# Both attentions of a ViT and Mamba tower with scores and value products in tiles of 32 rows by 32 columns

## The diff under test

- Scores: 24 matmuls of 32 rows by 32 columns (two heads for 32 tokens) in place of 8 of 96 rows. Each pair of heads is one tile of the array, and the three pairs write to banks 4, 5 and 6.
- Only two masked copies (even and odd heads, `hx` with `parity`) in place of six; no unmasked copy `qk` of them any more. The sums of magnitudes read the bank directly, and ScalarE's copies follow those sums in the first attention.
- No block diagonal: the masked scores go to `pm`, the transposed softmax stays in `pmT`. Value products: 48 matmuls of 32 rows by 32 columns in place of 12 of 128 rows; the four groups of 32 tokens write to banks 3 to 6, and one instruction reads all four.
- Second attention: maximum and subtraction per half of the heads, sums per half, value products per half; the residual matmul comes after the scores, the `neg` mask is added before them. GpSimd does nothing for the attentions but the biases and the roots.

```diff
-        hx = early[0:HALF, 0:2 * HH * T].rearrange("p (m h t) -> p m h t", m=2, h=HH)
-        pbd = early[:, 2 * HH * T:(2 * HH + HEADS) * T].rearrange("p (h t) -> p h t", h=HEADS)
+        hx = early[0:HALF, 0:4 * T].rearrange("p (m k t) -> p m k t", m=2, k=2)
+        parity = sb("parity", [P, 2])
...
-        B = [ctx.enter_context(nc.psum_tensor(f"bank{n}", [P, 512], F32)) for n in range(8)]
+        B = [ctx.enter_context(nc.psum_tensor(f"bank{n}", [P, 512], F32)) for n in range(3)]
+        mid = ctx.enter_context(nc.psum_tensor("mid", [P, 4 * 512], F32))
+        B += [mid[:, 512 * n:512 * (n + 1)] for n in range(4)]
+        B.append(ctx.enter_context(nc.psum_tensor("bank7", [P, 512], F32)))
+
+        quarters = mid[0:HALF, :].rearrange("p (g c) -> p g c", g=4)[:, :, 0:64].rearrange("p g (h i) -> p h g i", h=2)
+
+
+        def by_quarter(ap):
+            return ap.rearrange("p h (g i) -> p h g i", g=4)
+
+        def scores_of(m):
+            return mid[:, 512:].rearrange("q (p c) -> q p c", p=3)[:, :, 64 * m:64 * (m + 1)].rearrange(
+                "q p (k i) -> q p k i", k=2)
...
                 pe.wait_ge(qkv_in[n], 16)
-                keep_warm((3, 2)[n], B[5])
+                if n == 0:
+                    keep_warm(3, B[5])
+                else:
+                    for p in range(3):
+                        mm(B[4 + p][:, 0:4 * 32], ident, neg.unsqueeze(1).broadcast_to([P, 4, 32]), True, False)
...
-                residual(n)
                 if n == 0:
+                    residual(0)
                     keep_warm(3, B[5])
 
 
                 pe.wait_ge(other_ready, n + 1)
-                pe.wait_ge(hx_ready, (2, 5)[n])
-                for g in range(4):
-                    for m in range(2):
-                        a = 32 * g
-                        ins = mm(scores[a:a + 32, m * HH * 32:(m + 1) * HH * 32], qk[:, 1, m, a:a + 32],
-                                 hx[:, m, :, a:a + 32], n == 0, n == 0 or m == 1)
+                pe.wait_ge(hx_ready, n + 1)
+                for m in range(2):
+                    for p in range(3):
+                        r = slice(32 * p, 32 * p + 32)
+                        for g in range(4):
+                            a = slice(32 * g, 32 * g + 32)
+                            ins = mm(B[4 + p][a, 64 * m:64 * (m + 1)], other[r, m, a], hx[r, m, :, a],
+                                     n == 0, n == 0 or m == 1)
                 ins.then_inc(s_mm, 1)
                 if n == 0:
-                    pe.wait_ge(vx_ready, 1)
-
-                    mm(B[4][:, 0:HEADS * 32], ident, neg.unsqueeze(1).broadcast_to([P, HEADS, 32]), True, False)
-                    keep_warm(2, B[5])
+                    keep_warm(2, B[1])
                 else:
+                    residual(1)
                     step_weights(1, B[0])
-                    keep_warm(3, B[5])
-
-                pe.wait_ge(pbd_ready, (6, 10)[n])
+
                 pe.wait_ge(vx_ready, n + 1)
-                for h in range(HEADS):
-                    half, pair, k = h // HH, h % HH // 2, h % 2
-                    ins = mm(B[5][32 * pair:32 * pair + 32, half * T:(half + 1) * T], vx[:, h, :], pbd[:, h, :],
-                             k == 0, k == 1)
-                    if n == 1 and h == HH - 1:
+                if n == 0:
+                    pe.wait_ge(masked, 2)
+                for half in range(2):
+                    if n == 1:
+                        pe.wait_ge(pm_turned, half + 1)
+                    if n == 1 and half == 1:
 
                         pe.wait_ge(rs_ready, 1)
                         for m in range(2):
-                            spread_sums = mm(B[7][0:HALF, m * T:(m + 1) * T],
+                            spread_sums = mm(B[2][0:HALF, m * T:(m + 1) * T],
                                              rsx[:, m * HALF:(m + 1) * HALF], ident)
                         spread_sums.then_inc(rs_spread, 1)
+                    for k in range(2):
+                        for p in range(3):
+                            h = half * HH + 2 * p + k
+                            for g in range(4):
+                                a = slice(32 * g, 32 * g + 32)
+                                ins = mm(B[3 + g][32 * p:32 * p + 32, 32 * half:32 * half + 32], vx[a, h, :],
+                                         (pm, pmT)[n][a, h, :], k == 0, k == 1)
                 ins.then_inc(pv_mm, 1)
-                keep_warm(3, B[3])
+                keep_warm(3, B[1])
...
-                act.wait_ge(qk_mm, 2 * n + 1)
-                act.activation(qk[:, 0, :, :], halves(B[1]), ACT.Copy).then_inc(qk_ready, 1)
-                act.wait_ge(qk_ready, n + 1)
-                for h in range((4, 2)[n]):
-                    ins = act.activation(hx[:, :, h, :], qk[:, 0, :, :], ACT.Copy,
-                                         scale=cst[0:HALF, C_HEAD + h:C_HEAD + h + 1])
+                if n == 0:
+                    act.wait_ge(parity_ready, 1)
+                    act.wait_ge(first_summed, 1)
+                else:
+                    act.wait_ge(qk_mm, 3)
+                for k in range(2):
+                    ins = act.activation(hx[:, :, k, :], halves(B[1]), ACT.Copy, scale=parity[0:HALF, k:k + 1])
                 ins.then_inc(hx_ready, 1)
-                if n == 1:
-
-                    act.wait_ge(qk_mm, 4)
-                    act.activation(qk[:, 1, :, :], halves(B[2]), ACT.Copy).then_inc(other_ready, 1)
...
-                    act.wait_ge(zeros, 2)
                     act.wait_ge(s_mm, 1)
-                    for a in (P // 2, P - 32):
-                        r = slice(a, a + 32)
-                        for i in range(2):
-                            c = slice(i * SEQ, (i + 1) * SEQ)
-                            act.activation(pbd[r, :, a + i * SEQ:a + (i + 1) * SEQ],
-                                           B[3][r, 0:HEADS * 32].rearrange("p (h j) -> p h j", h=HEADS)[:, :, c],
-                                           ACT.Copy, scale=mask[r, i * SEQ:i * SEQ + 1]).then_inc(pbd_ready, 1)
+                    for i in range(2):
+                        c = slice(i * SEQ, (i + 1) * SEQ)
+                        ins = act.activation(pm[:, :, :].rearrange("q (m p k) i -> q m p k i", m=2, p=3)[:, :, 2, :, c],
+                                             B[6][:, 0:4 * 32].rearrange("q (m k i) -> q m k i", m=2, k=2)[:, :, :, c],
+                                             ACT.Copy, scale=mask[:, i * SEQ:i * SEQ + 1])
+                    ins.then_inc(masked, 1)
+                    act.wait_ge(pv_mm, 1)
+                    act.activation(by_quarter(oT[:, :, :]), quarters, ACT.Copy).then_inc(o_ready, 1)
                 else:
                     for m in range(2):
                         act.wait_ge(sm_in, m + 1)
                         hh = slice(m * HH, (m + 1) * HH)
                         act.activation(pm[:, hh, :], pm[:, hh, :], ACT.Exp, scale=HD ** -0.5).then_inc(sm_out, 1)
-                    act.wait_ge(pm_turned, 2)
-                    for a in (P // 2, P - 32):
-                        r = slice(a, a + 32)
-                        act.activation(pbd[r, :, r], pmT[r, :, :], ACT.Copy).then_inc(pbd_ready, 1)
                     copy_step_weights(1, B[0])
+                    act.wait_ge(inverse_ready, 1)
+                    act.activation(rsx[:, :].rearrange("p (h d) -> p h d", d=HD),
+                                   sums[:, :].unsqueeze(2).broadcast_to([P, HEADS, HD]), ACT.Copy).then_inc(rs_ready, 1)
                     act.wait_ge(rs_spread, 1)
-                    act.activation(rbc[:, :, :], halves(B[7]), ACT.Copy).then_inc(rbc_ready, 1)
+                    act.activation(rbc[:, :, :], halves(B[2]), ACT.Copy).then_inc(rbc_ready, 1)
                     copy_step_weights(2, B[2])
-                if n == 0:
-                    act.wait_ge(pv_mm, 1)
-                    act.activation(oT[:, :, :], halves(B[5]), ACT.Copy).then_inc(o_ready, 1)
...
-            dve.wait_ge(qk_ready, 1)
-            summed = ch.step(V.tensor_reduce(l1[:, 0, :], qk[:, 0, :, :].rearrange("p m (b n) -> p (m b) n", n=SEQ), AX.X, ALU.add,
-                                    apply_absolute_value=True))
-            ch.after(summed)
+            dve.wait_ge(qk_mm, 1)
+            V.tensor_reduce(l1[:, 0, :], by_image(B[1][0:HALF, 0:2 * T]), AX.X, ALU.add, apply_absolute_value=True
+                            ).then_inc(first_summed, 1)
+            dve.wait_ge(first_summed, 1)
...
-            dve.wait_ge(zeros, 2)
             dve.wait_ge(s_mm, 1)
-            for g in range(2):
-                r = slice(32 * g, 32 * g + 32)
-                V.tensor_tensor(pbd[r, :, r], B[3][r, 0:HEADS * 32].rearrange("p (h j) -> p h j", h=HEADS),
-                                mask[r, :].unsqueeze(1).broadcast_to([32, HEADS, 32]), ALU.mult).then_inc(pbd_ready, 1)
+            for p in range(2):
```

(121 more changed lines are left out.)

## What the kernel has to compute

```python
# first attention
q = q / max(sum(|q|, tokens), EPS)
k = k / max(sum(|k|, tokens), EPS)
out = einsum('bhnd,bhde->bhne', q, einsum('bhnd,bhne->bhde', k, v))
h = layernorm(h + out @ w_proj.T + b_proj)
# second attention
q, k, v = split(ln(h) @ qkv_w)
att = softmax(einsum('bhqd,bhkd->bhqk', q, k) * hd ** -0.5)
h2 = h + einsum('bhqk,bhkd->bhqd', att, v) @ proj_w + proj_b
```

## The kernel as it stood

| | |
|---|---|
| median of 3 runs | 144.51 us (144.5 to 145.74) |
| profiled execution, its own time | 145.72 us |
| span of its slowest core (core 6) | 143.7 us (all cores 139.9 to 143.7) |
| mean granted clock of that core | 0.978 |
| TensorE busy, matmuls and weight loads | 126.9 us (88%) x947, 99.9 us (69%) x947 |
| VectorE, ScalarE, GpSimd busy | 67.3 us (47%), 60.5 us (42%), 28.1 us (20%) |
| chain that ended last, by engine | PE 57%, DVE 14%, issue 14%, ACT 8%, DMA 3%, POOL 2% |

### One profiled run, no edit

The page is one execution under the profiler, slowest core; times in us unless marked ns, Lnnn a source line. Parts: engine busy times, 40 slices in busy tenths (PEclk is TensorE's granted clock), DMA queues, the critical chain, the costliest instruction groups (busy, mean ns, idle before and its releaser), DMA issues.

```text
span 143.7 us, 2503 instructions; the slowest of 8 cores (139.9 to 143.7 us)
## 1 busy us (share of the span) xinstructions
PE 126.9 (88%) x947; PEld 99.9 (69%) x947; DVE 67.3 (47%) x197; ACT 60.5 (42%) x181; POOL 28.1 (20%) x40
## 2 busy tenths in 40 slices
PE   7699999989998999999999998995687868889960
PEld 2464567845754589899999993983476757679950
DVE  0034941532565463111020124456897999438762
ACT  3008302641535158541805700589939775022210
POOL 1003003502401400000000001005988660100001
PEclk9999999999999999998899999999968999999998
DMA  4899999999999999999710000000000000000000
GB/s 132 186 313 315 264 203 329 258 422 268 324 310 340 340 320 253 196 223 224 181 59 0 5 0 0 0 0 5 0 0 0 2 2 0 5 0 0 0 0 27
DMA packets 5181, 19.78 MB, mean 138 GB/s; under 512 B 969, under 2 KB 1618, under 8 KB 4466
## 3 DMA queue, kind: packets, MB, share of 16 engines
q1 hardware_dynamic: 5170, 19.63, 48.4%
HBM read 19.53 MB, written 0.10 MB: 137 GB/s over the span
## 4 chain that ended last, share of the span: by engine, by line
PE 57%; DVE 14%; issue 14%; ACT 8%; DMA 3%; POOL 2%; SPq 1%; POOLq 0%; DVEq 0%; ACTq 0%
PE bank L341 56%; DVE w L1196 5%; DVE w L1208 3%; ACT bank L889 3%; DMA pa<-in_pa 3%; POOL rstd L1297 2%; ACT early L797 1%; ACT b_sb L878 1%; DVE st L973 1%; ACT early L808 1%; DVE h L978 1%; DVE pmT L1057 0%; PE bank L523 0%; PE bank L351 0%; POOLq L98 0%
## 5 line engine op out<-in xcount | busy, mean ns | idle before, releaser
L341 PE MATMUL bank<-const-bfloat16-1.0 128*128 128x512 bf16 x71 | 20.8, 415 | 1.2 <-PEq L1456 0.8
L341 PE MATMUL bank<-w,cst 128*128 128x128 f32 x96 | 15.0, 306 | 5.3 <-DVE w L1208 5.2
L341 PE MATMUL bank<-h2T,w 128*128 128x128 f32 (+1 forms) x192 | 19.4, 289 | 0.0
L1297 POOL TENSOR_TENSOR rstd<-ve,half_neg 128x1 f32<-128x1 f32 x7 | 3.9, 564 | 77.8 <-DVE ve L983 65.0
L834 ACT ACTIVATE he<-bank,cst 128x128 f32<-128x128 f32 x48 | 13.2, 375 | 13.3 <-PE bank L341 13.3
L341 PEld LDWEIGHTS bank<-h2T,w 128*128 128x128 f32 (+1 forms) x192 | 17.9, 196 | 1.3 <-issue 0.2
L341 PEld LDWEIGHTS bank<-w,cst 128*128 128x128 f32 x96 | 13.0, 211 | 7.1 <-DVE w L1208 7.1
L1353 POOL TENSOR_TENSOR w<-b_sb,w 128x512 f32<-128x512 f32 x12 | 15.1, 1287 | 12.8 <-ACT b_sb L878 12.6
L341 PE MATMUL bank<-w,he 128*128 128x192 f32 x96 | 16.2, 327 | 0.0
L1196 DVE TENSOR_TENSOR_SCAN w<-bank,w 128x512 f32<-128x512 f32 x12 | 14.6, 1219 | 2.4 <-POOL w L1353 1.5
L341 PEld LDWEIGHTS bank<-w,he 128*128 128x128 f32 x96 | 15.7, 191 | 0.0
(11 more groups left out here) (213 smaller groups left out, 166.1 us busy)
## 6 DMA issues: line engine op xcount, KB each, us to landing
w<-in_w SPq DMA_DIRECT2D x4, 1152.0 KB, 26.6
w<-in_w1a SPq DMA_DIRECT2D x4, 768.0 KB, 23.8
late<-in_tok_w SPq DMA_DIRECT2D x6, 480.0 KB, 8.5
late<-in_f SPq DMA_DIRECT2D x2, 864.0 KB, 27.1
w<-in_w1b SPq DMA_DIRECT2D x4, 384.0 KB, 23.8
qkv_w<-in_qkv SPq DMA_DIRECT2D x2, 432.0 KB, 15.0
f_w<-in_f SPq DMA_DIRECT2D x1, 864.0 KB, 29.3
xdt_wT<-in_xdt_wT SPq DMA_DIRECT2D x1, 576.0 KB, 14.3
```

Source lines behind the costliest of these rows:

```text
L341: return nc.tensor.matmul(o, l, r, start=first, stop=last)
L1297: G.tensor_tensor(rstd[:, n:n + 1], ve[:, n:n + 1], half_neg[:, n:n + 1], ALU.pow).then_inc(rstd_ready, 1)
```

## Forecast, written ahead of the run

Both attentions were taken as one serial chain, mostly TensorE, with the experts starting at its end. About +0.95 us in the first and +0.45 in the second gave +1.4, less overlap +1.2: 145.7 us, range 142.5 to 148.4.

## On the chip

Faster: a run takes 1.2% less time than it did.

| | before | changed |
|---|---|---|
| median, 13 runs each | 145.21 us | 144.15 us |
| ratio to the kernel before, run beside it, 95% interval | | 0.9877 [0.9841, 0.9914] |
| profiled execution, its own time | 145.72 us | 142.96 us |
| span of its slowest core | 143.7 us | 140.9 us (core 6 again) |

The account below looks back on a forecast made before the run.

Parts of the forecast that it names:

- 25 ns for each matmul instruction of the new shape, with its load: Both attentions, TensorE: price start to start, from twelve 32-column loads covering 0.39 us, if one load takes 0.1 us.
- the term for the scores: Both attentions: scores go from 16 to 48 instructions, 0.95 us to 1.47, +0.5 us each.
- that for the first value products: First attention: value products go from 24 to 96 instructions, 1.10 us to 2.67, +1.55 us.
- The rest of the sum: Terms beside the instruction price: first attention's copies -0.85 and sums -0.25 us; second attention's starts 0.5 and 0.7 us earlier.
- masked copies: First attention: four in a row on ScalarE, 0.72 + 0.73 us, become two on each of two engines, 0.6 us: -0.85.
- sums of magnitudes: First attention: these sums no longer wait for a copy, -0.25 us.
- the head copies and the residual: Second attention: copies fall from six to two, residual moves behind the scores; scores start 0.5 us earlier, paying for their growth.
- the copies into the diagonals: Second attention: with these gone, the first half of the value products starts 0.7 us earlier.
- The second attention was forecast 0.45 us longer: Second attention's end: value products start 0.7 us earlier, but both halves grow by 1.2 us in all, +0.45.
- The strongest way to the other side: Neighbours on separate tiles issue every 15 ns: value products 1.7 us, scores 1.0, 143.1 us or less; faster by over 1%: 0.28.

## Review

### Why the prediction was wrong

The forecast was 145.7 us, a little slower; the kernel came out faster, 144.15 us against 145.21 in the medians, with a ratio of 0.9877 (interval 0.9841 to 0.9914). Main cause: the copies in front of the value products are gone and the scores start earlier, while the TensorE instructions that were to pay for this cost next to nothing. Where nothing stalls, both attentions take 21.19 us in place of 23.88. Of these 2.69 us, 1.66 were gained between the raw scores and the value products, where the copies had stood (0.84 and 0.82), 0.76 by an earlier start of the scores and 0.48 by the scores themselves; 0.21 were given back behind them. With waiting copies like the old ones put back alone, TensorE's new work left as it is, both attentions took 23.72 us and the kernel 0.9994 of the time before (0.9951 to 1.0037).

- **The step that failed: 25 ns for each matmul instruction of the new shape, with its load.** It came from twelve loads of the kernel before that covered 0.39 us, an average taken as the price. In the trace these twelve are 2 to 18 ns apart inside groups and 77 or 78 ns between the groups, so the average held pauses that the new shape does not have. In the changed kernel 96 loads follow each other at 8.7 ns, 48 scores take 0.72 us (forecast 1.47) and 96 value products 1.01 (forecast 2.67). So the term for the scores was not +0.5 us in each attention but -0.28 and -0.20, and that for the first value products not +1.55 but -0.11.
- The rest of the sum was sound. With 8.7 ns in place of 25 it gives the first attention 1.35 us less (an estimate: scores -0.26, value products +0.01, masked copies -0.85, sums of magnitudes -0.25); it measured 1.42 less.
- The price hardly depends on the order. With the four instructions of one tile issued one behind the other the 96 took 1.13 us, 10.0 ns each. "Different tiles can execute LdWeights and Matmul in parallel", says the Trainium skill, TensorEngine Tiling (Array Packing), Tiling Modes, Key Properties; the 0.12 us between the two orders is all that a new tile at every instruction was worth here over one at every fourth.
- The forecast that the masked copies would shrink by 0.85 us held (0.84: from 1.51 to 0.67 between first mask and value products). The sums of magnitudes gave 0.19 us for 0.25, the head copies and the residual 0.57 for 0.5, the copies into the diagonals 0.82 for 0.7.
- The second attention was forecast 0.45 us longer. It was 1.27 shorter on undisturbed cores: the same price again, 48 instructions a half at 0.62 us.
- The strongest way to the other side had been named: at 15 ns an instruction, 143.1 us or less. The price fell to that side and beyond, 8.7 ns, but the median stayed at 144.15 us, because of stalls that this rival did not have either. No row measured the price from below, and it got the smaller chance.
- **What the forecast did not have: TensorE waits for its own instructions.** Counting matmuls and loads, each attention has 208 more entries in TensorE's stream, many of them used up in bursts of 96 or 192 within a microsecond; there the stream can run out before it is refilled, by packets of 16 KB on a DMA queue of its own. Between the two halves of the value products of the second attention six of eight cores stood still for 0.3 to 1.3 us beyond the 0.37 us that they wait for ScalarE's copy of the inverse sums, and one of them lost another 1.4 us at a granted clock of 0.53. In the mean over the cores of the profiled execution the two attentions gained 1.9 us of the possible 2.7; the kernel's time goes by its slowest core, and the medians of all 13 runs differ by 1.06 us. That this difference to 2.7 is the stalls is likely but not shown, as only one of these runs was profiled.
- That the stalls are the instructions: 160 more of them ahead of everything moved the stall by exactly 96 entries on every core, 192 more in the first attention moved it by 64, the complements to 256. That the packet comes late because of the weights in the DMA queues: with the later weight loads held back it began 2.1 to 4.0 us into the second attention on seven cores, where it had begun after 6.1 to 8.4, and on these seven that attention took 12.30 or 12.31 us. On the eighth it began after 6.6 us and the attention took 12.84; its timeline has an idle time of 0.44 us one step of 256 entries earlier.
- That 144.15 us lies within the forecast's 142.5 to 148.4 is owed to the width of the range and to these stalls: without them the attentions' 2.69 us off 145.21 would have given some 142.5 us, an estimate.

Open: why TensorE goes on only 1.2 to 2.0 us after the packet has ended, how the slowest core of a run is picked by these stalls, and whether it is the fewer rows, the fewer columns or the separate tiles that make an instruction so cheap.

### What to carry to other kernels

A price read as the average of instructions of a larger shape can hold pauses that the new shape does not have, here 77 ns between groups whose members were 2 to 18 ns apart: look at single starts and at the smallest shape on the same engine, or give the low price its full chance. Splitting a block diagonal product into 32 by 32 tiles paid here through the vector work and the waits that it saved, with four times the instructions almost free. But count those instructions: a burst of a few hundred short ones, while the DMA queues are full of weights, can outrun the fetch. The stall shows as idle time on TensorE with all operands ready, put down to "issue" where it is long (1.41 to 4.67 us) and to the last releaser, long done, where it is short.

### What the runs showed of the hardware

- TensorE took 32 by 32 by 32 fp32 matmuls with their loads at 8.7 ns a pair (96 in 1.01 us), 10.0 ns with runs of four on one tile. The Trainium skill, TensorE: Matmul & The Clock Gate, Part 1, says that start to start never drops below about 25 ns; these rows are below that by a factor of near three, and the measurement decides.
- TensorE's instructions come in packets of 16 KB (9 in the changed kernel, 7 before), and a stall of 0.3 to 4.7 us appeared at steps of 256 instructions behind a burst while the DMA engines were full of weights. By the Trainium skill, Runtime: NRT & Kernel Launch, Instruction fetch mechanics, a 16 KB block is 256 instructions; the moves by 96 and 64 entries agree. The same section calls the cost of crossing one "mostly hidden"; in the kernel before it was (second attention 13.57 to 13.59 us on all cores), in the changed one it was not (12.30 to 15.00 us).
- Behind a stall of 1.7 us the granted clock fell to 0.53 on one core (near 1.2 of 2.4 GHz), while idle times of 1.41 and 1.44 us on two other cores left it at 1.00. The length alone does not decide: with the first value products done twice, one core kept 1.00 behind a stall of 1.98 us, and with the copies put back the clock fell to 0.50 on one core whose idle times (1.47 and 0.34 us) were those of the seven others, where it stayed at 1.00.
